# Late pieces' statistics in two lots, their moments on GpSimd, and the variance's sign turned by VectorE

## The chip, the cores and the metric

The kernel runs on all 8 cores of one Trainium2 chip, the same program on each. The time is device microseconds (us) of the slowest core, median of several runs. Before the change it is 123.03 us (three runs, 122.99 to 123.12).

## The reference

The input x has the shape (4, 32, 98, 384). It is normalised by groups of 12 channels over all 32 x 98 positions, then goes through a causal attention along the 32 steps with 12 heads, a projection, and the residual sum.

```python
def _gn(v, G=32, eps=1e-05):
    B_, H_, W_, C_ = v.shape
    g = v.reshape(B_, H_, W_, G, C_ // G)
    m = jnp.mean(g, axis=(1, 2, 4), keepdims=True)
    s = jnp.var(g, axis=(1, 2, 4), keepdims=True)
    return ((g - m) / jnp.sqrt(s + eps)).reshape(v.shape)

def _L0_conv_ref(x, w_qkv, w_proj, b_proj):
    qkv = (x @ w_qkv.T).reshape(B, T, N, 3, H, hd)
    q, k, v = jnp.transpose(qkv, (3, 0, 4, 2, 1, 5))
    attn = jnp.einsum('bhnqd,bhnkd->bhnqk', q, k) * scale
    attn = jnp.where(causal_mask, -jnp.inf, attn)
    attn = jax.nn.softmax(attn, axis=-1)
    out = jnp.einsum('bhnqk,bhnkd->bhnqd', attn, v)
    ...
    return out @ w_proj.T + b_proj

x = x + _L0_conv_ref(_gn(x), L0_conv_w_qkv, L0_conv_w_proj, L0_conv_b_proj)
```

## The kernel before

Two cores share one of the four batches: each loads the whole of it (12 pieces, channels on partitions), takes the statistics of all of it, and computes the attention of its own half (pieces 0 to 3). Nothing can be multiplied before the variance is known, because the weights are scaled by 1/sqrt(var + eps) as they are split into a high and a low part. VectorE takes pieces 0, 1, 2, 3 and 5 by bn_stats; ScalarE takes the sums and squared sums of 4 and 6, with a reference mean taken from piece 0 as the origin; the pieces 7 to 11 are shared, the squared sums on ScalarE and the sums on VectorE. TensorE adds all of these over the partitions of a group in one PSUM row of three columns: the negative sum, the sum and the squared sum, so that VectorE gets the variance with one instruction (first column times second, plus third). GpSimd then takes the power -0.5, ScalarE scales the first weights, and TensorE begins the products of q, k and v. While the statistics run, TensorE multiplies zeros (`keep_awake`).

Of the kernel before, what the change touches and what calls it, by code (L numbers as in the profile page):

```python
# [5 lines left out]
ALU = mybir.AluOpType  # L6
# [6 lines left out]
P = 128  # L13
# [6 lines left out]
GP = CG // KC  # L20
EPS = 1e-5
# [28 lines left out]
PIECE_W = [KC * n for n in BLOCK_N] + [1024, 1024, 512, 512, 512, 480, 368, 272]  # L50
assert sum(PIECE_W) == KC * N * T
PIECES = len(PIECE_W)
PIECE_AT = [sum(PIECE_W[:i]) for i in range(PIECES + 1)]
STATS_MAX = 512


RANGED = (0, 1, 2, 3, 5)
SCALAR_SUMMED = (4, 6)
SUMMED = SCALAR_SUMMED + (7, 8, 9, 10, 11)
assert sorted(RANGED + SUMMED) == list(range(PIECES))  # L60
STATS = [-(-wide // STATS_MAX) if i in RANGED else 0 for i, wide in enumerate(PIECE_W)]
STATS_AT = [sum(STATS[:i]) for i in range(PIECES + 1)]
SCRAP = max(PIECE_W[i] for i in SUMMED)
SUMS_WIDE = P
RANGED_SHARE = sum(PIECE_W[i] for i in RANGED) / sum(PIECE_W)

# [69 lines left out]
def windowed_norm_attention_kernel(nc, x, w, b_proj, out):  # L138
    with ExitStack() as ctx:
        def sb(name, shape, dt=F32):  # L140
            return ctx.enter_context(nc.sbuf_tensor(name, shape, dt))

        def sem(name):
            return ctx.enter_context(nc.semaphore(name))
# [27 lines left out]
        parity = sb("parity", [P, PAIR])  # L172
        member = sb("member", [P, P // GP, GP])

        mean_share, sum_share, off_share = (sb(f"{name}_share", [P, P // GP, GP]) for name in ("mean", "sum", "off"))
        minus_half = sb("minus_half", [P, 1])
        zero = sb("zero", [P, 1])
        idle = p_pair[0][:, 0:C // (PAIR * T), :, :].rearrange("p h s t -> p (h s t)")
        warm = sb("warm", [P, 1])

        raw = sb("raw", [P, STATS_AT[-1], 6])
        first_mv = sb("first_mv", [P, 2])
        mv = sb("mv", [P, 2])
        ref = sb("ref", [P, 1])
        below_ref = sb("below_ref", [P, 1])
        moments = sb("moments", [P, 1 + SUMS_WIDE])

        sums = sb("sums", [P, len(SUMMED), SUMS_WIDE])
        scalar_total = sb("scalar_total", [P, 3])
        var = sb("var", [P, 1])  # L190
        mean = sb("mean", [P, 1])
        rstd = sb("rstd", [P, 1])
# [8 lines left out]
        o_bank = ctx.enter_context(nc.psum_tensor("o_bank", [P, PAIR, 512], F32))  # L201

        ref_ps = o_bank[:, 0, 0:1]

        group_ps = o_bank[:, 1, 0:3]
        group_first = o_bank[:, 1, 0:1 + SUMS_WIDE]
        group_wide = o_bank[:, 1, 1:1 + SUMS_WIDE]

        scraps = [k_pair[i][:, :, :, :, :].rearrange("p e n s k -> p (e n s k)")[:, 0:2 * SCRAP] for i in range(2)]

# [15 lines left out]
        raw_done = sem("raw_done")  # L226
        first_mean = sem("first_mean")
        ref_summed = sem("ref_summed")
        ref_kept = sem("ref_kept")
        shares_ready = sem("shares_ready")  # L230
        aggregated = sem("aggregated")
        scalar_summed = sem("scalar_summed")
        vector_summed = sem("vector_summed")
        total_step = sem("total_step")
        sums_cleared = sem("sums_cleared")
        moments_step = sem("moments_step")
        moments_ready = sem("moments_ready")
        group_summed = sem("group_summed")
        group_step = sem("group_step")
        var_ready = sem("var_ready")  # L240
        rstd_ready = sem("rstd_ready")
        x_hi = sem("x_hi")
# [94 lines left out]
        def _(pe):  # L337
            def over_groups(dst, weights, src, **flags):

                return pe.matmul(dst, weights[:, :, :].rearrange("p g e -> p (g e)"), src, **flags)  # L340
# [86 lines left out]
            def keep_awake(steps, wide=C):  # L427

                for _ in range(steps):
                    pe.matmul(acc[0][:, 0:wide], idle[:, 0:P], idle[:, 0:wide], start=True, stop=True)  # L430


            pe.wait_ge(member_ready, 3)
            pe.wait_ge(idle_cleared, 1)
# [2 lines left out]
            pe.wait_ge(raw_done, STATS_AT[3])  # L437
            keep_awake(2)
            pe.wait_ge(raw_done, STATS_AT[4])
            keep_awake(2)  # L440
            pe.wait_ge(raw_done, STATS_AT[-1])
            keep_awake(1)
            pe.wait_ge(shares_ready, 3)
            pe.wait_ge(moments_ready, 1)
            over_groups(group_first, mean_share, moments[:, :], start=True, stop=False)
            for n, i in enumerate(SUMMED):
                if i not in SCALAR_SUMMED:
                    pe.wait_ge(vector_summed, n + 1 - len(SCALAR_SUMMED))
                    over_groups(group_ps[:, 0:1], off_share, sums[:, n, 0:1], start=False, stop=False)
                    pe.wait_ge(scalar_summed, n + 1 + len(SCALAR_SUMMED))  # L450
                    mm = over_groups(group_wide, sum_share, sums[:, n, :], start=False, stop=i == SUMMED[-1])
                if n == len(SCALAR_SUMMED):
                    pe.wait_ge(total_step, 2)
                    over_groups(group_ps, sum_share, scalar_total[:, :], start=False, stop=False)
            mm.then_inc(group_summed, 1)
            keep_awake(1)
            keep_awake(3, P)
            for unit in PROLOGUE:
# [11 lines left out]
        def _(act):  # L470
# [52 lines left out]
            done = 0  # L523
            for n, i in enumerate(SUMMED):
                act.wait_ge(x_loaded[i], 16)
                src = x_all[:, PIECE_AT[i]:PIECE_AT[i + 1]]
                for column, function in enumerate((ACT.Identity, ACT.Square)):
                    if column or i in SCALAR_SUMMED:
                        at = SCRAP * (done % 2)
# [30 lines left out]
        def _(dve):  # L560
# [72 lines left out]
                    dve.bn_stats(raw[:, STATS_AT[i] + n, :], x_all[:, at:at + wide // parts]).then_inc(raw_done, 1)  # L633

            def aggregate(dst, parts, done):
                dve.wait_ge(raw_done, parts)
                dve.bn_aggr(dst[:, :], raw[:, 0:parts, :].rearrange("p i e -> p (i e)")).then_inc(done, 1)

            def keep_ref():
                dve.wait_ge(ref_summed, 1)  # L640
                dve.tensor_scalar(below_ref[:, :], ref_ps, -1.0, None, ALU.mult).then_inc(ref_kept, 1)
                dve.tensor_copy(ref[:, :], ref_ps).then_inc(ref_kept, 1)

            def take_moments():

                dve.wait_ge(ref_kept, 2)
                aggregate(mv, STATS_AT[-1], aggregated)
                dve.wait_ge(aggregated, 1)
                dve.tensor_tensor(moments[:, 0:1], ref[:, :], mv[:, 0:1], ALU.subtract).then_inc(moments_step, 1)
                dve.tensor_tensor(moments[:, 1:2], mv[:, 0:1], ref[:, :], ALU.subtract).then_inc(moments_step, 1)  # L650
                dve.tensor_scalar(mv[:, 1:2], mv[:, 1:2], EPS / RANGED_SHARE, None, ALU.add).then_inc(moments_step, 1)
                dve.wait_ge(moments_step, 3)
                dve.scalar_tensor_tensor(moments[:, 2:3], moments[:, 0:1], moments[:, 0:1], mv[:, 1:2],
                                         ALU.mult, ALU.add).then_inc(moments_ready, 1)

            def sum_distance(n):
                i, done = SUMMED[n], n - len(SCALAR_SUMMED)
# [20 lines left out]

            for i in RANGED:
                dve.wait_ge(x_loaded[i], 16)  # L680
                local_stats(i)
                if i == 0:
                    aggregate(first_mv, STATS[0], first_mean)
                if i == 2:
                    keep_ref()
            dve.wait_ge(sums_cleared, 2)
            take_moments()
            for n in range(len(SCALAR_SUMMED), len(SUMMED)):
                dve.wait_ge(x_loaded[SUMMED[n]], 16)
                sum_distance(n)  # L690

            dve.wait_ge(group_summed, 1)
            dve.tensor_scalar(var[:, :], group_ps[:, 0:1], group_ps[:, 1:2], group_ps[:, 2:3], ALU.mult, ALU.add).then_inc(var_ready, 1)  # L693
            dve.tensor_tensor(mean[:, :], group_ps[:, 1:2], ref[:, :], ALU.add).then_inc(group_step, 1)
            split_mean()
            dve.wait_ge(rstd_ready, 1)
            split_w_lo(range(4))
# [36 lines left out]
        def _(pool):  # L734
# [14 lines left out]
            def bias_v(t):  # L749
# [4 lines left out]
                    pool.wait_ge(kept, kept_count(("v", t, 0)))  # L754
                pool.tensor_tensor(v_of(t)[0:n, :], v_of(t)[0:n, :], v_bias[0:n, :], ALU.subtract).then_inc(v_biased, 1)  # L755

            pool.memset(zero[:, :], 0.0).then_inc(cleared, 1)

            pool.memset(member[:, :, :], 1.0 / GP).then_inc(member_ready, 1)
# [7 lines left out]
                               base=GP - 1, pattern=[[GP, P // GP], [0, GP]], channel_multiplier=-1).then_inc(member_ready, 1)  # L767

            pool.wait_ge(member_ready, 3)
            for weights, share in ((mean_share, RANGED_SHARE), (sum_share, 1 / PIECE_AT[-1]), (off_share, -1 / PIECE_AT[-1])):  # L770
                pool.tensor_scalar(weights[:, :, :], member[:, :, :], share, None, ALU.mult).then_inc(shares_ready, 1)
            pool.memset(sums[:, :, :], 0.0).then_inc(sums_cleared, 1)
            pool.memset(moments[:, :], 0.0).then_inc(sums_cleared, 1)

            pool.wait_ge(cleared, 3)
            for q in range(QUADS):
# [5 lines left out]
            for b in range(NB):  # L782
                pool.wait_ge(x_hi, b + 1)
                at = own_tokens(b)
                pool.tensor_tensor(xs[1][:, :, at], piece(x_all, b), xs[0][:, :, at], ALU.subtract).then_inc(x_split, 1)  # L785
            pool.wait_ge(scalar_summed, 2 * len(SCALAR_SUMMED))
            pool.tensor_tensor(scalar_total[:, 1:3], sums[:, 0, 0:2], sums[:, 1, 0:2], ALU.add).then_inc(total_step, 1)
            pool.wait_ge(total_step, 1)
            pool.tensor_scalar(scalar_total[:, 0:1], scalar_total[:, 1:2], -1.0, None, ALU.mult).then_inc(total_step, 1)
            pool.wait_ge(var_ready, 1)  # L790
            pool.tensor_tensor(rstd[:, :], var[:, :], minus_half[:, :], ALU.pow).then_inc(rstd_ready, 1)  # L791
            means = mean[:, :].unsqueeze(2).to_broadcast([P, KC, T])
# [75 lines left out]
```

## Time and profile before

| what | value |
|---|---|
| time, median of 3 runs | 123.03 us |
| the profiled execution's own time | 123.61 us |
| its span (slowest core, core 5) | 121.9 us |
| spans of the 8 cores | 120.0 to 121.9 us |
| busy: PE, PEld | 105.8 us (87%), 95.3 us (78%) |
| busy: DVE, ACT, POOL | 75.4 us (62%), 58.3 us (48%), 62.0 us (51%) |
| chain that ended last: PE, DMA, DVE | 85%, 8%, 2% |

The span runs from the first to the last instruction on the slowest core; the execution's own time also holds what lies around it. Busy times are unions of an engine's instructions (PE is matmuls, PEld the loads of their weights). The chain of waits is followed back from the last instruction. The statistics fill the first 24 us; from 24.61 us the products run.

### The profile page before, as it was taken

What the parts mean: (1) busy time and instruction counts of PE and PEld (TensorE: products, weight loads), DVE (VectorE), ACT (ScalarE), POOL (GpSimd) and SP (SyncE); (2) the same over time, 40 slices, a digit from 0 to 9 for tenths busy, and PEclk for the clock granted to TensorE, in tenths of its full rate; (3) what the DMA queues carried; (4) which work ended last, traced back from release to release, by engine and by line L of the source; (5) the groups of instructions that cost most, each with busy time, mean ns of one, the idle gap of its engine ahead of it and who ended that gap; (6) DMA issues with size and microseconds to landing.
All of it is one profiled execution on the core that took longest, in us unless ns stands there. A gap on an engine that the chain in (4) does not pass through costs nothing.

```text
span 121.9 us, 3943 instructions; the slowest of 8 cores (120.0 to 121.9 us)
## 1 busy us (share of the span) xinstructions
PE 105.8 (87%) x1670; PEld 95.3 (78%) x1670; DVE 75.4 (62%) x164; ACT 58.3 (48%) x109; POOL 62.0 (51%) x70
## 2 busy tenths in 40 slices
PE   0010599999999999999999999999999999999990
PEld 0010346889999999888898889999999999887890
DVE  1057749579119840399155946983995699787542
ACT  4036799399750973346773523871641440230200
POOL 7849981220002990089449962890695289162000
PEclk9999999999999999999999999999999999999999
DMA  2999999950002000000000000000000000500464
GB/s 64 215 268 308 322 311 330 328 211 3 5 3 48 6 0 0 5 0 0 5 5 3 0 5 5 0 5 0 5 0 5 5 0 0 202 0 5 194 250 153
DMA packets 3617, 9.98 MB, mean 82 GB/s; under 512 B 560, under 2 KB 1552, under 8 KB 3600
## 3 DMA queue, kind: packets, MB, share of 16 engines
q1 hardware_dynamic: 3600, 9.74, 25.1%
q8 instruction: 13, 0.21, 0.7%
q14 instruction: 4, 0.03, 0.1%
HBM read 7.18 MB, written 2.41 MB: 79 GB/s over the span
## 4 chain that ended last, share of the span: by engine, by line
PE 85%; DMA 8%; DVE 2%; SPq 1%; POOL 0%; issue 0%; ACT 0%; DVEq 0%; ACTq 0%
PE acc L388 32%; PE acc L383 17%; PE acc L385 16%; DMA x_all<-in_x 8%; PE s_bank L402 6%; PE o_bank L421 6%; PE acc L430 5%; PE o_bank L340 3%; DVE raw L633 2%; PE acc L370 1%; SPq L307 1%; POOL rstd L791 0%; ACT w_hi L540 0%; DVE x_all L606 0%; DVE var L693 0%
## 5 line engine op out<-in xcount | busy, mean ns | idle before, releaser
L739 POOL TENSOR_TENSOR probs<-probs,peak 128x384 f32<-128x384 f32 (+1 forms) x13 | 10.8, 832 | 34.4 <-DVE peak L573 34.4
L746 POOL TENSOR_TENSOR p_pair<-probs,inv_pair 128x768 f32<-128x768 f32 (+1 forms) x13 | 19.3, 1484 | 2.2 <-DVE inv_pair L582 0.9
L571 DVE TENSOR_TENSOR probs<-s_bank,mask 128x384 f32<-128x384 f32 (+1 forms) x13 | 7.2, 550 | 18.0 <-PE s_bank L402 18.0
L388 PE MATMUL acc<-x_hi,w_hi 128*128 128x386 f32 (+3 forms) x72 | 17.1, 344 | 0.3 <-ACT w_hi L540 0.3
L388 PE MATMUL acc<-x_lo,w_hi 128*128 128x386 f32 (+3 forms) x72 | 16.9, 344 | 0.0
L388 PE MATMUL acc<-x_hi,w_lo 128*128 128x386 f32 (+3 forms) x72 | 16.8, 341 | 0.0
L496 ACT ACTIVATE k_pair<-acc,k_bias,parity 128x384 f32<-128x384 f32 (+2 forms) x24 | 14.6, 673 | 2.6 <-PE acc L388 2.3
L388 PEld LDWEIGHTS acc<-x_hi,w_hi 128*128 128x128 f32 x72 | 12.7, 189 | 1.2 <-issue 0.5
L388 PEld LDWEIGHTS acc<-x_hi,w_lo 128*128 128x128 f32 x72 | 12.6, 189 | 0.8
L388 PEld LDWEIGHTS acc<-x_lo,w_hi 128*128 128x128 f32 x72 | 12.6, 189 | 0.8
L755 POOL TENSOR_TENSOR x_all<-x_all,v_bias 128x384 f32<-128x384 f32 (+1 forms) x13 | 13.2, 1017 | 0.0
L590 DVE STREAM_TRANSPOSE pT_pair<-p_pair 128x768 f32<-128x768 f32 (+1 forms) x13 | 12.6, 966 | 0.7 <-POOL p_pair L746 0.7
L633 DVE BATCH_NORM_STATS2 raw<-x_all 128x6 f32<-128x384 f32 (+2 forms) x13 | 7.2, 608 | 8.8 <-DMA x_all<-in_x 8.8
L512 ACT CAST oT_hi<-o_bank 128x384 fp32r<-128x384 f32 (+1 forms) x13 | 5.4, 465 | 13.8 <-PE o_bank L421 13.8
L486 ACT COPY x_all<-acc 128x384 f32<-128x384 f32 x12 | 5.7, 477 | 12.9 <-PE acc L383 12.7
L430 PE MATMUL acc<-p_pair 128*128 128x384 f32 (+1 forms) x18 | 8.0, 610 | 4.1 <-DVE raw L633 4.1
L492 ACT ACTIVATE x_all<-acc,bias 128x384 f32<-128x384 f32 (+2 forms) x12 | 7.0, 588 | 8.5 <-PE acc L388 6.6
L785 POOL TENSOR_TENSOR x_lo<-x_all,x_hi 128x1152 fp32r<-128x1152 f32 (+2 forms) x4 | 9.5, 2404 | 1.9 <-ACT x_hi L519 1.9
L504 ACT ACTIVATE probs<-probs 128x384 f32<-128x384 f32 (+1 forms) x13 | 6.8, 526 | 6.6 <-POOL probs L739 6.2
L430 PEld LDWEIGHTS acc<-p_pair 128*128 128x128 f32 x18 | 4.3, 267 | 6.9 <-DVE raw L633 4.6
L383 PE MATMUL acc<-w_hi,x_hi 128*128 128x384 f32 x36 | 8.9, 355 | 0.0
L608 DVE SCALAR_TENSOR_TENSOR x_all<-acc,b_in,x_all 128x384 f32<-128x384 f32 (+3 forms) x12 | 6.9, 598 | 2.8 <-PE acc L385 2.8
(89 smaller groups left out, 198.9 us busy)
## 6 DMA issues: line engine op xcount, KB each, us to landing
w_raw<-in_w SPq DMA_DIRECT2D x4, 576.0 KB, 14.5
x_all<-in_x SPq DMA_DIRECT2D x2, 576.0 KB, 7.0
out<-x_all SPq DMA_DIRECT2D x2, 576.0 KB, 3.0
x_all<-in_x SPq DMA_DIRECT2D x2, 512.0 KB, 12.2
x_all<-in_x SPq DMA_DIRECT2D x1, 768.0 KB, 9.8
x_all<-in_x SPq DMA_DIRECT2D x3, 256.0 KB, 12.7
out<-x_all SPq DMA_DIRECT2D x1, 768.0 KB, 3.4
x_all<-in_x SPq DMA_DIRECT2D x1, 432.0 KB, 10.8
```

The costliest lines, as they stand in the source:

```text
L383: mm = pe.matmul(dst, xs[xi][:, k, at:at + P], ws[wi][:, 2, k, :], **flags)
L385: mm = pe.matmul(dst, ws[wi][:, 3, k, e * P:(e + 1) * P], oT[i % OTS][xi][:, k, 0:n], **flags)
L388: mm = pe.matmul(dst, ws[wi][:, KINDS.index(kind), k, e * P:(e + 1) * P], xs[xi][:, k, last - n:last], **flags)
L402: mm = pe.matmul(s_bank[T * q:T * q + T, r, to:to + HALF], qT[b % 2][at, c, first + T * q:first + T * q + T], k_pair[b % 2][at, c, first / ...
L430: pe.matmul(acc[0][:, 0:wide], idle[:, 0:P], idle[:, 0:wide], start=True, stop=True)
L496: a = act.activation(k_pair[i % 2][:, e, 0:BLOCK_N[i] // T, slot, :], src.rearrange("p (n k) -> p n k", k=T), ACT.Identity, bias=k_bias[:, ...
L590: dve.transpose(pT_pair[t % 2][0:n].rearrange("p h s t -> p (h s t)"), p_pair[t % 2][0:n].rearrange("p h s k -> p (h s k)")).then_inc(p_re ...
L633: dve.bn_stats(raw[:, STATS_AT[i] + n, :], x_all[:, at:at + wide // parts]).then_inc(raw_done, 1)
L739: pool.tensor_tensor(p, p, peak[0:n, t % 2, :].unsqueeze(2).to_broadcast([n, H, T]), ALU.subtract).then_inc(shifted, 1)
L746: pool.tensor_tensor(p_pair[t % 2][0:n], probs[t % 2][0:n].unsqueeze(2).to_broadcast([n, H, PAIR, T]), inv_pair[0:n, t % 2].unsqueeze(3).t ...
L755: pool.tensor_tensor(v_of(t)[0:n, :], v_of(t)[0:n, :], v_bias[0:n, :], ALU.subtract).then_inc(v_biased, 1)
L785: pool.tensor_tensor(xs[1][:, :, at], piece(x_all, b), xs[0][:, :, at], ALU.subtract).then_inc(x_split, 1)
```

## The change

Two pieces that were summed against the reference mean (8 and 9) and one that ScalarE had summed (6) go to bn_stats on VectorE. The pieces of bn_stats form two lots, aggregated one by one: (0, 1, 2, 3, 5, 6) and (8, 9). ScalarE takes both sums of 4 and 7, and the squared sums of 10 and 11, whose sums stay on VectorE. The moments about the reference mean move from VectorE to GpSimd, once for each lot. TensorE adds the terms in the order in which they come, each with one product; there is no column of negative sums any more. The PSUM row has two columns (sum, squared sum); VectorE takes mean squared minus the second, and a further instruction multiplies by -1. The products of zeros before the end of the statistics are placed otherwise.

```diff
--- before.py
+++ after.py
@@ -54,15 +54,17 @@
 STATS_MAX = 512
 
 
-RANGED = (0, 1, 2, 3, 5)
-SCALAR_SUMMED = (4, 6)
-SUMMED = SCALAR_SUMMED + (7, 8, 9, 10, 11)
+
+LOTS = ((0, 1, 2, 3, 5, 6), (8, 9))
+RANGED = LOTS[0] + LOTS[1]
+SCALAR_SUMMED = (4, 7)
+SUMMED = SCALAR_SUMMED + (10, 11)
 assert sorted(RANGED + SUMMED) == list(range(PIECES))
 STATS = [-(-wide // STATS_MAX) if i in RANGED else 0 for i, wide in enumerate(PIECE_W)]
 STATS_AT = [sum(STATS[:i]) for i in range(PIECES + 1)]
 SCRAP = max(PIECE_W[i] for i in SUMMED)
 SUMS_WIDE = P
-RANGED_SHARE = sum(PIECE_W[i] for i in RANGED) / sum(PIECE_W)
+LOT_SHARES = [sum(PIECE_W[i] for i in lot) / sum(PIECE_W) for lot in LOTS]
 
 
 
@@ -172,7 +174,8 @@
         parity = sb("parity", [P, PAIR])
         member = sb("member", [P, P // GP, GP])
 
-        mean_share, sum_share, off_share = (sb(f"{name}_share", [P, P // GP, GP]) for name in ("mean", "sum", "off"))
+        lot_shares = [sb(f"lot_share{i}", [P, P // GP, GP]) for i in range(2)]
+        sum_share = sb("sum_share", [P, P // GP, GP])
         minus_half = sb("minus_half", [P, 1])
         zero = sb("zero", [P, 1])
         idle = p_pair[0][:, 0:C // (PAIR * T), :, :].rearrange("p h s t -> p (h s t)")
@@ -180,13 +183,13 @@
 
         raw = sb("raw", [P, STATS_AT[-1], 6])
         first_mv = sb("first_mv", [P, 2])
-        mv = sb("mv", [P, 2])
+        mvs = [sb(f"mv{i}", [P, 2]) for i in range(2)]
         ref = sb("ref", [P, 1])
         below_ref = sb("below_ref", [P, 1])
-        moments = sb("moments", [P, 1 + SUMS_WIDE])
+        moments = [sb(f"moments{i}", [P, SUMS_WIDE]) for i in range(2)]
 
         sums = sb("sums", [P, len(SUMMED), SUMS_WIDE])
-        scalar_total = sb("scalar_total", [P, 3])
+        minus_var = sb("minus_var", [P, 1])
         var = sb("var", [P, 1])
         mean = sb("mean", [P, 1])
         rstd = sb("rstd", [P, 1])
@@ -202,9 +205,8 @@
 
         ref_ps = o_bank[:, 0, 0:1]
 
-        group_ps = o_bank[:, 1, 0:3]
-        group_first = o_bank[:, 1, 0:1 + SUMS_WIDE]
-        group_wide = o_bank[:, 1, 1:1 + SUMS_WIDE]
+        group_ps = o_bank[:, 1, 0:2]
+        group_wide = o_bank[:, 1, 0:SUMS_WIDE]
 
         scraps = [k_pair[i][:, :, :, :, :].rearrange("p e n s k -> p (e n s k)")[:, 0:2 * SCRAP] for i in range(2)]
 
@@ -231,12 +233,12 @@
         aggregated = sem("aggregated")
         scalar_summed = sem("scalar_summed")
         vector_summed = sem("vector_summed")
-        total_step = sem("total_step")
         sums_cleared = sem("sums_cleared")
         moments_step = sem("moments_step")
         moments_ready = sem("moments_ready")
         group_summed = sem("group_summed")
         group_step = sem("group_step")
+        minus_var_ready = sem("minus_var_ready")
         var_ready = sem("var_ready")
         rstd_ready = sem("rstd_ready")
         x_hi = sem("x_hi")
@@ -429,6 +431,14 @@
                 for _ in range(steps):
                     pe.matmul(acc[0][:, 0:wide], idle[:, 0:P], idle[:, 0:wide], start=True, stop=True)
 
+            def add_sums(n):
+
+                if n >= len(SCALAR_SUMMED):
+                    pe.wait_ge(vector_summed, n + 1 - len(SCALAR_SUMMED))
+                pe.wait_ge(scalar_summed, n + 1 + min(n + 1, len(SCALAR_SUMMED)))
+                dst, wide = (group_wide, SUMS_WIDE) if n < len(SCALAR_SUMMED) else (group_ps, 2)
+                return over_groups(dst, sum_share, sums[:, n, 0:wide], start=False, stop=n == len(SUMMED) - 1)
+
 
             pe.wait_ge(member_ready, 3)
             pe.wait_ge(idle_cleared, 1)
@@ -437,22 +447,21 @@
             pe.wait_ge(raw_done, STATS_AT[3])
             keep_awake(2)
             pe.wait_ge(raw_done, STATS_AT[4])
-            keep_awake(2)
-            pe.wait_ge(raw_done, STATS_AT[-1])
             keep_awake(1)
+
             pe.wait_ge(shares_ready, 3)
+            over_groups(group_wide, sum_share, idle[:, 0:SUMS_WIDE], start=True, stop=False)
+            add_sums(0)
+            keep_awake(1)
+            add_sums(1)
+            keep_awake(1)
             pe.wait_ge(moments_ready, 1)
-            over_groups(group_first, mean_share, moments[:, :], start=True, stop=False)
-            for n, i in enumerate(SUMMED):
-                if i not in SCALAR_SUMMED:
-                    pe.wait_ge(vector_summed, n + 1 - len(SCALAR_SUMMED))
-                    over_groups(group_ps[:, 0:1], off_share, sums[:, n, 0:1], start=False, stop=False)
-                    pe.wait_ge(scalar_summed, n + 1 + len(SCALAR_SUMMED))
-                    mm = over_groups(group_wide, sum_share, sums[:, n, :], start=False, stop=i == SUMMED[-1])
-                if n == len(SCALAR_SUMMED):
-                    pe.wait_ge(total_step, 2)
-                    over_groups(group_ps, sum_share, scalar_total[:, :], start=False, stop=False)
-            mm.then_inc(group_summed, 1)
+            over_groups(group_wide, lot_shares[0], moments[0][:, :], start=False, stop=False)
+            keep_awake(1, P)
+            add_sums(2)
+            pe.wait_ge(moments_ready, 2)
+            over_groups(group_ps, lot_shares[1], moments[1][:, 0:2], start=False, stop=False)
+            add_sums(3).then_inc(group_summed, 1)
             keep_awake(1)
             keep_awake(3, P)
             for unit in PROLOGUE:
@@ -633,25 +642,13 @@
                     dve.bn_stats(raw[:, STATS_AT[i] + n, :], x_all[:, at:at + wide // parts]).then_inc(raw_done, 1)
 
             def aggregate(dst, parts, done):
-                dve.wait_ge(raw_done, parts)
-                dve.bn_aggr(dst[:, :], raw[:, 0:parts, :].rearrange("p i e -> p (i e)")).then_inc(done, 1)
+                dve.wait_ge(raw_done, parts.stop)
+                dve.bn_aggr(dst[:, :], raw[:, parts, :].rearrange("p i e -> p (i e)")).then_inc(done, 1)
 
             def keep_ref():
                 dve.wait_ge(ref_summed, 1)
                 dve.tensor_scalar(below_ref[:, :], ref_ps, -1.0, None, ALU.mult).then_inc(ref_kept, 1)
                 dve.tensor_copy(ref[:, :], ref_ps).then_inc(ref_kept, 1)
-
-            def take_moments():
-
-                dve.wait_ge(ref_kept, 2)
-                aggregate(mv, STATS_AT[-1], aggregated)
-                dve.wait_ge(aggregated, 1)
-                dve.tensor_tensor(moments[:, 0:1], ref[:, :], mv[:, 0:1], ALU.subtract).then_inc(moments_step, 1)
-                dve.tensor_tensor(moments[:, 1:2], mv[:, 0:1], ref[:, :], ALU.subtract).then_inc(moments_step, 1)
-                dve.tensor_scalar(mv[:, 1:2], mv[:, 1:2], EPS / RANGED_SHARE, None, ALU.add).then_inc(moments_step, 1)
-                dve.wait_ge(moments_step, 3)
-                dve.scalar_tensor_tensor(moments[:, 2:3], moments[:, 0:1], moments[:, 0:1], mv[:, 1:2],
-                                         ALU.mult, ALU.add).then_inc(moments_ready, 1)
 
             def sum_distance(n):
                 i, done = SUMMED[n], n - len(SCALAR_SUMMED)
@@ -680,18 +677,25 @@
                 dve.wait_ge(x_loaded[i], 16)
                 local_stats(i)
                 if i == 0:
-                    aggregate(first_mv, STATS[0], first_mean)
+                    aggregate(first_mv, slice(0, STATS[0]), first_mean)
                 if i == 2:
                     keep_ref()
-            dve.wait_ge(sums_cleared, 2)
-            take_moments()
+                if i == LOTS[0][-1]:
+                    aggregate(mvs[0], slice(0, STATS_AT[i + 1]), aggregated)
+                if i == LOTS[1][-1]:
+                    aggregate(mvs[1], slice(STATS_AT[LOTS[1][0]], STATS_AT[i + 1]), aggregated)
+            dve.wait_ge(ref_kept, 2)
+            dve.wait_ge(sums_cleared, 1)
             for n in range(len(SCALAR_SUMMED), len(SUMMED)):
                 dve.wait_ge(x_loaded[SUMMED[n]], 16)
                 sum_distance(n)
 
             dve.wait_ge(group_summed, 1)
-            dve.tensor_scalar(var[:, :], group_ps[:, 0:1], group_ps[:, 1:2], group_ps[:, 2:3], ALU.mult, ALU.add).then_inc(var_ready, 1)
-            dve.tensor_tensor(mean[:, :], group_ps[:, 1:2], ref[:, :], ALU.add).then_inc(group_step, 1)
+            dve.tensor_scalar(minus_var[:, :], group_ps[:, 0:1], group_ps[:, 0:1], group_ps[:, 1:2],
+                              ALU.mult, ALU.subtract).then_inc(minus_var_ready, 1)
+            dve.wait_ge(minus_var_ready, 1)
+            dve.tensor_scalar(var[:, :], minus_var[:, :], -1.0, None, ALU.mult).then_inc(var_ready, 1)
+            dve.tensor_tensor(mean[:, :], group_ps[:, 0:1], ref[:, :], ALU.add).then_inc(group_step, 1)
             split_mean()
             dve.wait_ge(rstd_ready, 1)
             split_w_lo(range(4))
@@ -754,6 +758,18 @@
                     pool.wait_ge(kept, kept_count(("v", t, 0)))
                 pool.tensor_tensor(v_of(t)[0:n, :], v_of(t)[0:n, :], v_bias[0:n, :], ALU.subtract).then_inc(v_biased, 1)
 
+            def take_moments(i):
+
+                mv, to, before = mvs[i], moments[i], 3 * i
+                pool.wait_ge(aggregated, i + 1)
+                pool.tensor_tensor(to[:, 0:1], mv[:, 0:1], ref[:, :], ALU.subtract).then_inc(moments_step, 1)
+                if i == 0:
+                    pool.tensor_scalar(mv[:, 1:2], mv[:, 1:2], EPS / LOT_SHARES[0], None, ALU.add).then_inc(moments_step, 1)
+                pool.wait_ge(moments_step, before + (2 if i == 0 else 1))
+                pool.tensor_tensor(to[:, 1:2], to[:, 0:1], to[:, 0:1], ALU.mult).then_inc(moments_step, 1)
+                pool.wait_ge(moments_step, before + (3 if i == 0 else 2))
+                pool.tensor_tensor(to[:, 1:2], to[:, 1:2], mv[:, 1:2], ALU.add).then_inc(moments_ready, 1)
+
             pool.memset(zero[:, :], 0.0).then_inc(cleared, 1)
 
             pool.memset(member[:, :, :], 1.0 / GP).then_inc(member_ready, 1)
@@ -767,10 +783,12 @@
                                base=GP - 1, pattern=[[GP, P // GP], [0, GP]], channel_multiplier=-1).then_inc(member_ready, 1)
 
             pool.wait_ge(member_ready, 3)
-            for weights, share in ((mean_share, RANGED_SHARE), (sum_share, 1 / PIECE_AT[-1]), (off_share, -1 / PIECE_AT[-1])):
+            for weights, share in ((lot_shares[0], LOT_SHARES[0]), (lot_shares[1], LOT_SHARES[1]),
+                                   (sum_share, 1 / PIECE_AT[-1])):
                 pool.tensor_scalar(weights[:, :, :], member[:, :, :], share, None, ALU.mult).then_inc(shares_ready, 1)
             pool.memset(sums[:, :, :], 0.0).then_inc(sums_cleared, 1)
-            pool.memset(moments[:, :], 0.0).then_inc(sums_cleared, 1)
+            for i in range(2):
+                pool.memset(moments[i][:, :], 0.0).then_inc(sums_cleared, 1)
 
             pool.wait_ge(cleared, 3)
             for q in range(QUADS):
@@ -783,10 +801,10 @@
                 pool.wait_ge(x_hi, b + 1)
                 at = own_tokens(b)
                 pool.tensor_tensor(xs[1][:, :, at], piece(x_all, b), xs[0][:, :, at], ALU.subtract).then_inc(x_split, 1)
-            pool.wait_ge(scalar_summed, 2 * len(SCALAR_SUMMED))
-            pool.tensor_tensor(scalar_total[:, 1:3], sums[:, 0, 0:2], sums[:, 1, 0:2], ALU.add).then_inc(total_step, 1)
-            pool.wait_ge(total_step, 1)
-            pool.tensor_scalar(scalar_total[:, 0:1], scalar_total[:, 1:2], -1.0, None, ALU.mult).then_inc(total_step, 1)
+            pool.wait_ge(ref_kept, 2)
+            pool.wait_ge(sums_cleared, 3)
+            take_moments(0)
+            take_moments(1)
             pool.wait_ge(var_ready, 1)
             pool.tensor_tensor(rstd[:, :], var[:, :], minus_half[:, :], ALU.pow).then_inc(rstd_ready, 1)
             means = mean[:, :].unsqueeze(2).to_broadcast([P, KC, T])
```

## Rows read from the trace of the kernel before

**Rows 1.** Timeline of core 5, end of the statistics: start us, us, engine, line, operation.

```profile
21.70 0.49 DVE L660 TENSOR_SCALAR_CACHE_REDUCE k_pair<-x_all,ref 128x272 f32<-128x272 f32 x1
...
22.53 0.47 PE L340 MATMUL o_bank<-sums,sum_share 128*128 128x128 f32 x2
...
23.04 0.29 DVE L693 TENSOR_SCALAR var<-o_bank 128x1 f32<-128x1 f32 x1 [0.84 <-PE o_bank L340]
```

**Rows 2.** The same timeline, 16 to 19 us: statistics, their aggregation, GpSimd's small step.

```profile
16.79 1.29 DVE L633 BATCH_NORM_STATS2 raw<-x_all 128x6 f32<-128x512 f32 x2 [2.24 <-DMA x_all<-in_x]
...
18.21 0.51 DVE L637 BATCH_NORM_AGGREGATE mv<-raw 128x2 f32<-128x78 f32 x1
...
18.98 0.20 POOL L787 TENSOR_TENSOR scalar_total<-sums 128x2 f32<-128x2 f32 x1 [1.07 <-ACT k_pair L532]
```

**Rows 3.** The same timeline, TensorE's products of zeros before and after the sums.

```profile
13.45 6.49 PE L430 MATMUL acc<-p_pair 128*128 128x384 f32 x10 [4.13 <-DVE raw L633]
...
22.83 1.48 PE L430 MATMUL acc<-p_pair 128*128 128x384 f32 x8
```

## The prediction

> Where the change acts the kernel is bound by a serial chain: last sums, TensorE's addition over groups, variance, power, first scaled weights, first product at 24.61 us. From there the chain of waits is nearly all TensorE to the end, so what the chain gains or loses should arrive at the end almost whole.
>
> Before, VectorE's last sum runs from 21.70 to 22.19 us, and the last group product ends at 23.00 [rows 1]. These 0.81 us hold two products, the negative sum and then the sum; the change leaves one narrow product, which I take as 0.45 us. That gives back about 0.35 us.
>
> VectorE's load changes little: three bn_stats of about 0.65 us, an aggregation of 0.51 and a short one [rows 2] replace one aggregation, four small steps and three sums. Starting from 18.08, waiting for pieces 8 and 9, I put its last sum's end at 21.90, 0.3 us earlier. ScalarE drops three squared sums and ends before it. The second lot's moments are three chained GpSimd steps of some 0.29 us (0.20 of work and the gap) [rows 2], ready near 21.75, just inside.
>
> The sign costs one more VectorE instruction between variance and power; with the variance's 0.29 us as an upper bound [rows 1], I take 0.22. The sum is 0.35 + 0.3 - 0.22, about 0.4 us less: 122.65 us.
>
> The strongest way to the other side is TensorE: ten wide products of zeros took 0.65 us each at first, and the later ones far less [rows 3]; with fewer of them early it may still run at the slow rate when the products begin, and a few us of products at the slow rate would make it about 124.3 us. A milder rival is GpSimd's moments landing last, which gives 123.0.
>
> I predict 122.65 us, between 122.2 and 123.3 in 8 of 10 cases; faster by over 0.2% 0.60, within 0.2% 0.24, slower by over 0.2% 0.16.

## The result: slower, with the statistics earlier and three new stalls

The kernel with the change took 125.30 us (median of 6 runs) against 122.95 us before. The ratio is 1.018, with a 95% interval of 1.015 to 1.021: about 2.2 us slower. In some executions, whatever the kernel, cores run at a lower granted clock and take longer (one of the six here, 134.19 us with 0.85 on two cores, and among the experiments two of ten and one of two); the ratios leave these out. In the profiled executions all eight cores became slower: their spans lay between 120.0 and 121.9 us before and between 121.9 and 123.9 us after.

The statistics did end earlier. These lines are the timeline of the kernel after, on its slowest core (core 5, as before), and answer to [rows 1] and [rows 2]:

```profile
18.10 0.54 DVE L646 BATCH_NORM_AGGREGATE mv<-raw 128x2 f32<-128x84 f32 x1
...
19.45 0.66 DVE L642 BATCH_NORM_STATS2 raw<-x_all 128x6 f32<-128x480 f32 x1 [0.26 <-DMA x_all<-in_x]
...
20.15 0.21 DVE L646 BATCH_NORM_AGGREGATE mv<-raw 128x2 f32<-128x12 f32 x1
...
20.82 0.49 DVE L657 TENSOR_SCALAR_CACHE_REDUCE k_pair<-x_all,ref 128x272 f32<-128x272 f32 x1
...
20.97 0.19 POOL L771 TENSOR_TENSOR moments<-moments,mv 128x1 f32<-128x1 f32 x1
...
21.46 0.36 PE L342 MATMUL o_bank<-sums,sum_share 128*128 128x2 f32 x2
...
21.86 0.29 DVE L694 TENSOR_SCALAR minus_var<-o_bank 128x1 f32<-128x1 f32 x1 [0.54 <-PE o_bank L342]
22.18 0.15 DVE L697 TENSOR_SCALAR var<-minus_var 128x1 f32<-128x1 f32 x1
...
23.62 0.93 PE L390 MATMUL acc<-x_hi,w_hi 128*128 128x386 f32 x3 [0.38 <-ACT w_hi L549]
```

The last sum ends at 21.31 us (22.19 before), the last group product at 21.82 (23.00), and the first product of q, k and v starts at 23.62 instead of 24.61. In this execution the core had a lead of 0.99 us.

TensorE's products of zeros, of [rows 3], in the same timeline:

```profile
13.28 3.72 PE L432 MATMUL acc<-p_pair 128*128 128x384 f32 x6 [4.34 <-DVE raw L642]
...
21.68 1.56 PE L432 MATMUL acc<-p_pair 128*128 128x384 f32 x8
```

The first six still take 0.62 us each; the eight behind the last sum take 1.56 us, as against 1.48, at a granted clock of 1.00 (the higher of its two levels, 2.4 GHz) in both. So fewer of them ahead did not leave TensorE slow.

It loses the lead of 0.99 us, and more, 50 us later, in a stretch that the change doesn't touch. The chain of waits of the kernel before, on core 5 (start us, us, what; L402 is the scores, L421 the attends):

```profile
71.29 1.58 PE acc L383 x9
72.88 1.19 PE s_bank L402 x82
74.07 1.13 PE o_bank L421 x79
75.20 1.78 PE acc L383 x9
```

The same chain after, where L404 is the scores and L423 the attends:

```profile
70.31 1.58 PE acc L385 x9
71.90 1.17 PE s_bank L404 x82
73.07 0.48 PE o_bank L423 x34
73.55 1.15 issue
74.70 0.84 PE o_bank L423 x43
75.54 1.78 PE acc L385 x9
...
85.17 0.50 PE o_bank L423 x36
85.67 0.56 issue
86.23 0.84 PE o_bank L423 x43
...
96.73 0.53 PE o_bank L423 x37
97.26 0.62 issue
97.88 0.71 PE o_bank L423 x45
```

Up to the scores at 71.90 the kernel after is a copy of the one before, 0.98 us ahead. Then, in the middle of an attend, TensorE stands for 1.15 us, and it does so twice more, for 0.56 and 0.62 us. "issue" means that the engine waited for nothing that the profile shows: the waits of an attend stand ahead of its first product, and VectorE's last transpose of probabilities had ended at 70.38 us, 2.7 us before this attend began. The stalls are 2.33 us, and the three cut attends take some 0.6 us more besides. Together that is nearly all of the 3.0 us by which core 5 needs longer from its first product on.

All cores show the loss, with one to three such stalls each. From the first product's weight load to the end of the span (with some 2.9 us behind the last product) the eight cores needed 97.2 to 97.3 us before, mean 97.25, and 99.1 to 100.3 us after, mean 99.57. On every core it is the same three attends that grew, by 1.28, 0.41 and 0.60 us on average; that is 2.29 of the 2.32 us.

A hint at what TensorE lacks there stands among the transfers. The page lists two queues that carry instructions, and this one has all that come in 16 KB; its line is the same before and after:

```profile
q8 instruction: 13, 0.21, 0.7%
```

That is 13 transfers of 16 KB. Before, one of them starts between 70.3 and 70.5 us, some 2.5 us ahead of the scores at 72.88; this is the DMA view of that window (packets, MB, share of 16 engines):

```profile
DMA packets 1, 0.02 MB, mean 82 GB/s; under 512 B 0, under 2 KB 0, under 8 KB 0
...
q8 instruction: 1, 0.02, 41.2%
```

After, the same view shows none from 68 to 72.2 us, and one between 72.2 and 72.4 us, when the scores have begun:

```profile
DMA packets 0, 0.00 MB, mean 0 GB/s; under 512 B 0, under 2 KB 0, under 8 KB 0
```

```profile
q8 instruction: 1, 0.02, 32.7%
```

The share gives the transfer's time: 0.327 x 16 x 0.2 us = 1.05 us, so it ends near 73.3 us. TensorE stops at 73.55 and goes on at 74.70. The transfer had thus landed 0.2 us before TensorE stopped, and nothing else moved on this core's DMA engines until TensorE went on, 1.4 us after the landing. Ahead of the second and third stall, too, the 16 KB transfer started later than before: 0.56 and 0.30 us ahead of the scores, as the mean of the eight cores, instead of 1.90 and 1.49.

### The profile page after: what moved, and what is told of

It is laid out like the page before. It is cut to its first block, busy times and chain, and to the rows that moved or that the text cites. A ratio compares the mean times of both kernels' runs of the same rounds, so it can differ in the third digit from the quotient of the medians.

```text
span 123.9 us, 3918 instructions; the slowest of 8 cores (121.9 to 123.9 us)
## 1 busy us (share of the span) xinstructions
PE 104.2 (84%) x1662; PEld 93.7 (76%) x1662; DVE 75.9 (61%) x159; ACT 56.1 (45%) x103; POOL 62.8 (51%) x76
## 4 chain that ended last, share of the span: by engine, by line
PE 77%; DMA 10%; SPq 5%; issue 3%; DVE 2%; POOL 0%; ACT 0%; DVEq 0%; ACTq 0%
PE acc L390 32%; PE acc L385 16%; PE acc L387 16%; DMA x_all<-in_x 10%; PE o_bank L423 6%; PE s_bank L404 6%; SPq L309 5%; PE acc L372 1%; PE o_bank L342 1%; DVE raw L642 1%; DVE k_pair L657 0%; POOL rstd L809 0%; ACT w_hi L549 0%; DVE x_all L615 0%; DVE minus_var L694 0%
## 5 line engine op out<-in xcount | busy, mean ns | idle before, releaser
L642 DVE BATCH_NORM_STATS2 raw<-x_all 128x6 f32<-128x512 f32 (+3 forms) x16 | 9.1, 617 | 8.4 <-DMA x_all<-in_x 8.4
L495 ACT COPY x_all<-acc 128x384 f32<-128x384 f32 x12 | 5.7, 477 | 13.6 <-PE acc L385 13.4
L432 PE MATMUL acc<-p_pair 128*128 128x384 f32 (+1 forms) x20 | 7.3, 496 | 4.3 <-DVE raw L642 4.3
L423 PE MATMUL o_bank<-pT_pair,x_all 64*32 64x64 f32 (+1 forms) x600 | 8.8, 223 | 2.3 <-issue 2.3
L423 PEld LDWEIGHTS o_bank<-pT_pair,x_all 64*32 64x32 f32 (+1 forms) x600 | 7.3, 105 | 3.3 <-issue 3.2
```

Of the source, the lines that this page charges most:

```text
L423: mm = pe.matmul(o_bank[HD * h:HD * h + HD, r, to:to + wide], v_of(t)[at, head * HD:(head + 1) * HD], pT_pair[t % 2][at, head, :, :].rearr ...
```

## Experiments

Theory A: TensorE's program is loaded in blocks of 16 KB, one ahead of need. Scores and attends eat instructions fastest: each pair of tiles has 384 of them in 2.3 us. The change makes TensorE's program 15 instructions shorter (the trace has 3,437 of them instead of 3,452: four products less at four instructions each, one wait more; the expectations count two more in either case). So the ends of the blocks fall 15 instructions later in the work, and blocks that were asked for during the slow products are asked for shortly before the scores or during them. Theory B, the rival: the new order and the earlier start of the products make something else late: another engine, a transfer or the clock. The runs of the kernel before beside these four gave 122.96 us (median of 13).

### The old length of TensorE's program, by 15 waits while it idles

```diff
             pe.wait_ge(idle_cleared, 1)
+            for _ in range(30):
+                pe.wait_ge(idle_cleared, 1)
             pe.wait_ge(first_mean, 1)
```

(The build puts two waits into one instruction: 30 make 15.)

> This is the kernel after with 15 further waits in TensorE's program, on a semaphore that has long been set, put ahead of its first product while it idles. The built program of TensorE has 3,439 instructions after and 3,454 before; with these it has 3,454 again. Theory A: the loss comes from where the ends of the 16 KB instruction blocks fall in TensorE's program. In the trace after, a block is asked for late, at the start of the scores, and TensorE stalls for 1.15, 0.56 and 0.62 us in the middle of three attends on core 5. With the old length the blocks are asked for before the scores again, the stalls go (none over 0.1 us), the stretch from the first product to the last is 97.2 us again instead of 100.2, and the time is 122.0 to 122.7 us. Theory B: the loss comes from the new order and the earlier start of the products (another engine, a transfer or the clock late later on). Then the stalls stay and the time is 124.8 to 125.7 us.

Measured: 123.05 us (median of 10), ratio to before 0.9999 (0.9982 to 1.0015). No core shows a stall; from the first product to the end of the span they need 97.1 to 97.3 us, mean 97.24. The chain of waits on core 5:

```profile
72.14 1.17 PE s_bank L404 x82
73.31 1.04 PE o_bank L423 x73
74.35 1.77 PE acc L385 x9
```

The transfer starts between 69.4 and 69.6 us, some 2.6 us ahead of the scores; again the DMA view of that window:

```profile
q8 instruction: 1, 0.02, 41.9%
```

Fifteen instructions that do nothing take away all that was lost behind the first product, with the change's order and its earlier start left as they were. Theory B falls. The time is 0.35 us above the range of theory A, though: there is no loss any more, but no gain either.

### The kernel before, 15 instructions shorter

```diff
                     pe.wait_ge(vector_summed, n + 1 - len(SCALAR_SUMMED))
-                    over_groups(group_ps[:, 0:1], off_share, sums[:, n, 0:1], start=False, stop=False)
                     pe.wait_ge(scalar_summed, n + 1 + len(SCALAR_SUMMED))
```

> This is the kernel before without the five one-column products of the negative sums (so the variance lacks that part), which makes TensorE's program 15 instructions shorter, 3,439, the length of the kernel after; nothing else of the change is made. Theory A (the place of the instruction blocks): stalls of 0.5 to 1.2 us appear in the attends from about 74 us on, the stretch from the first product to the last grows from 97.2 to about 99.5 us, and the time is 124.3 to 125.5 us. Theory B (the new order and the earlier start): no stall comes, and the time is 122.6 to 123.0 us, a little faster for the five products less.

Measured: 125.78 us, ratio 1.0215 (1.0173 to 1.0256), 0.28 us above the range of theory A. From the first product to the end the cores need 99.6 to 100.3 us, mean 99.97; there are 22 stalls on the eight cores, where the kernel after has 18. Core 5 has the three stalls of the kernel after, of the same lengths:

```profile
72.06 1.17 PE s_bank L402 x82
73.23 0.48 PE o_bank L421 x34
73.72 1.15 issue
74.87 0.84 PE o_bank L421 x43
...
85.84 0.56 issue
...
97.43 0.62 issue
```

The five products are 20 instructions, and five waits that they carried then stand by themselves, which makes 15 less. The loss thus comes without the change's lots, moments or sign: 15 instructions less make it.

### The same 15 waits, behind the first stall

```diff
                 for t in ATTENDS[g]:
                     attend(t)
+                if g == 3:
+                    for _ in range(30):
+                        pe.wait_ge(idle_cleared, 1)
                 for unit in FILLS[g]:
```

> This is the kernel after with the same 15 waits, put right behind the attends of the fourth group (where the first stall is) and ahead of the products that follow. Theory A: what stands before them keeps its place, so the first stall (about 1.0 to 1.15 us near 73.5) stays; what stands behind them moves by 15 instructions, so the second and third stalls (0.56 and 0.62 us on core 5) go. The time is 123.2 to 124.2 us. Theory B: all three stay, near 125. If it were only that more waits help wherever they stand, all three would go and the time would be as with the early ones.

Measured: 126.89 us in one execution, far above the forecast. Its slowest core, with a span of 125.2 us, had a granted clock of 0.984; these are lines of core 5, with 1.000 and 123.1 us:

```profile
72.37 0.48 PE o_bank L423 x34
72.85 1.15 issue
74.01 0.84 PE o_bank L423 x43
74.85 1.55 issue
76.40 1.82 PE acc L385 x9
...
84.90 1.20 PE s_bank L404 x84
86.10 1.03 PE o_bank L423 x74
...
95.62 1.17 PE s_bank L404 x82
96.79 1.03 PE o_bank L423 x73
```

The first stall stays at 1.15 us, and the second and third are gone on all cores, as theory A has it: only what stands behind the waits moves. The forecast of the time missed a price: in the middle of the work the 15 waits themselves take 1.55 us (the second "issue"), 0.10 us each. Ahead of the first product, where TensorE idles, they cost nothing that shows.

### Half of them

```diff
+            for _ in range(14):
+                pe.wait_ge(idle_cleared, 1)
             pe.wait_ge(first_mean, 1)
```

> This is the kernel after with 7 further waits ahead of TensorE's first product, half of the 15. Theory A: each block is asked for some 0.6 us sooner (7 instructions at about 0.09 us in the products), so the second and third stall go or nearly go, and the first is smaller or stays; the time lies between the two, 122.4 to 124.3 us. Theory B: no difference, 124.8 to 125.7 us.

Measured: 124.44 us in one execution, just above the forecast range, and mean 98.66 us from the first product to the end. On core 5 one stall is left, of 1.30 us, and the other two are gone:

```profile
73.36 0.45 PE o_bank L423 x32
73.81 1.30 issue
75.10 0.84 PE o_bank L423 x45
...
85.58 1.03 PE o_bank L423 x73
...
96.31 1.11 PE o_bank L423 x80
```

One core of the eight still has 0.31 us of the third; the first is there on all eight. So the loss goes with the number of instructions in steps, block by block, and not with the order of the statistics.

The 16 KB transfers ahead of the second and third stall started 0.73 and 0.45 us sooner against the scores than in the kernel after, as the mean of the cores. The one ahead of the first hardly did (0.05 us, where 0.6 was expected), though 15 waits moved it by 2.9 us. Why it moves in such a jump stays open.

Four of the kernels here have such stalls, 57 over their eight cores, and these show two things more. TensorE always stands at the same numbers of its own instructions, counted in the trace: at 1,723 (32 times), 2,235 (9 times), or 2,746 and 2,747 (16 times). And it goes on 1.24 to 1.56 us after a 16 KB transfer has landed.

## Why the prediction was wrong: the lead was lost where the change touches nothing

**The main cause.** The change shortens TensorE's program by 15 instructions of 3,452. With that, the ends of the 16 KB blocks in which the program is loaded fall elsewhere in the work, and TensorE stalls in the middle of up to three later attends (the products of probabilities and values), for 1.15, 0.56 and 0.62 us on the slowest core. From the first product to the end of the span the eight cores needed 99.57 us on average instead of 97.25: 2.3 us lost. With 15 idle wait instructions put ahead of TensorE's first product, so that the length was the old one, that stretch was 97.24 us, no stall was left, and the kernel took 123.05 us against 122.96 before. The kernel before, made 15 instructions shorter and otherwise left alone but for five small products, took 125.78 us and had the same three stalls. The same waits put behind the first stall left that one and removed the two that follow. In all kernels with stalls, every one of the 57 stands at one of three places in TensorE's stream, at its instruction 1,723, 2,235 or 2,746 (twice 2,747), with the change and without it, and ends 1.24 to 1.56 us after a 16 KB transfer has landed. That these transfers are TensorE's own blocks is inferred from this and from their starts, which move with the length of its program; the trace doesn't name their owner. How far ahead a block is asked for, and what TensorE does in the time from the landing to its next product, stays open.

The Trainium skill, "Runtime: NRT & Kernel Launch", section "Instruction fetch mechanics", says that an engine's instruction memory is refilled in 16 KiB blocks of 256 instructions while it executes, and that crossing a block's end is "mostly hidden". The trace agrees on the blocks (13 transfers, 0.21 MB), by that count the 3,437 instructions are 13.4 blocks, and the three places of the stalls, 512 and 511 instructions apart, are two blocks from each other. It doesn't agree on the price in this kernel: where the transfer started after the scores had begun, one crossing cost 1.15 us, and the measurement decides.

**The step that failed.** The prediction held that behind the first product the chain is nearly all TensorE, "so what the chain gains or loses should arrive at the end almost whole". That took the time behind the first product to be the same before and after. It was not: it grew from 97.25 to 99.57 us, since it also hangs on where TensorE's instructions stand. The profile before could have raised the question: two tiles of scores and attends run 192 weight loads and 192 products in 2.3 us. Nothing in it showed that the kernel stood within 15 instructions of a stall.

**The terms ahead of the first product.** One narrow product instead of two behind the last sum was put at 0.45 us instead of 0.81; it measured 0.51 (21.31 to 21.82). The second instruction for the sign was put at 0.22 us; from the start of the variance to the start of the power it is 0.56 us instead of 0.37, so 0.19. GpSimd's three chained steps for the second lot took 0.27 us each and ended at 21.16, ahead of the last sum at 21.31, as forecast. From the start of the last sum to the first product the path thus became 0.11 us shorter on core 5 (2.91 to 2.80 us), near the forecast of 0.35 - 0.22 = 0.13. (The forecast's three terms add up to 0.43 us, so to 122.60 and not 122.65 us; nothing hangs on that.)

**The mis-sized term.** The last sum was to end 0.3 us earlier. On core 5 it ended 0.88 us earlier, but over the eight cores of the profiled executions 0.25 us (20.98 to 20.73), and with the stalls removed by the 15 waits only 0.10 us (20.88). Nor does the lead reach the times: with the stalls removed, the spans of all eight cores were 0.20 us shorter on average (120.42 against 120.62, means of 8 and 13 executions) and the slowest core's 0.03 us (121.21 against 121.25, each uncertain by some 0.07), so the time was that of before (ratio 0.9999, 0.9982 to 1.0015). Two things speak to this. The profiled execution of before, at 123.61 us, lay 0.65 us above the median; its slowest span was 121.9 us, with 97.3 us behind the first product as on every core, so its first product, and with it the last sum ahead, was some 0.6 us later than on the slowest core of most executions, and the forecast took it as typical. And the new order hangs on arrivals: in the run with the old length VectorE idled 0.54 us on the slowest core until piece 9 had landed, where before it had no wait for data behind 16.79 us. How much each of the two took was not measured apart.

**The rivals of the forecast.** Its strongest rival, that TensorE would still run at a slow rate when the products begin, put the time at 124.3 us. That rate did not come, although the time is nearer to this figure: the granted clock was 1.00 (2.4 GHz) in these stretches, and the first 54 products of q and k took 9.96 us before and after. The milder one, GpSimd's moments landing last, did not come either (21.16 against 21.31).

## What to carry to other kernels

Count the instructions of an engine that runs dense strings of short ones before and after an edit, even if the edit lies far from them: a program a few instructions shorter can move a block's end into the dense stretch. A stall that the profile puts down to "issue", in the middle of identical instructions, with a 16 KB transfer on the instruction queue that landed less than 1.6 us before the engine goes on, is the sign of it here; some waits placed where the engine idles test it for nothing. And take a single profiled execution's start times only after comparing its own time with the median.

## What the runs showed of the hardware

Where TensorE has work, a wait instruction on a semaphore that had long been set cost about 0.10 us (15 of them, 1.55 us). A stall of 1.15 us in the attends came although the 16 KB transfer ahead of it took only 1.05 us and had landed 0.2 us before TensorE stopped: from its start to the next product 2.4 us went by, of which 1.4 us behind the landing. In all 57 stalls of the kernels run here, TensorE went on 1.24 to 1.56 us after such a landing.
